# Where the first head pair's later keys and its values are loaded, in a projection, attention and convolution kernel

## The diff under test

In the last pass only key chunks 0, 1 and 2 are loaded, one a step, with the first queries and the first row of maxima as before. Value chunks 0 to 2 and key chunk 3 are issued when SyncE enters the attention. In the first tile key chunk c (4 to 7) and value chunk c - 1 follow once 4 (c - 3) blocks of the tile are scored, and value chunk 7 last.

```diff
                     if s == LAST_PASS + 3:
                         sp.wait_ge(aa_stored, 16 * NCH)
                         sp.wait_ge(k_ext_set, 3)
-                        for c in range(NCH // 2):
-                            load_k(sp, 0, c)
+                        load_k(sp, 0, 0)
                     if s == LAST_PASS + 4:
                         load_q(sp, 0, 0, 0)
-                        for c in range(NCH // 2, NCH):
-                            load_k(sp, 0, c)
+                        load_k(sp, 0, 1)
                     if s == LAST_PASS + 5:
                         sp.wait_ge(q_ext_set, 3)
                         load_r(sp, 0)
-                        for slot in range(2):
-                            sp.wait_ge(v_stored[slot], 16 * 2 * NCH)
-                        for c in range(NCH // 2):
-                            load_v(sp, 0, c)
-                    if s == LAST_PASS + 6:
-                        for c in range(NCH // 2, NCH):
-                            load_v(sp, 0, c)
+                        load_k(sp, 0, 2)
                 store_squares(QK_STEPS - 1)
...
                 sp.wait_ge(aa_full_stored, 16 * CT * NCH)
                 sp.wait_ge(aa_stored, 16 * CT * NCH)
+                for slot in range(2):
+                    sp.wait_ge(v_stored[slot], 16 * 2 * NCH)
+
+                for c in range(3):
+                    load_v(sp, 0, c)
+                load_k(sp, 0, 3)
                 for tile in range(TILES):
...
                     if tile >= 2:
                         store(tile - 2)
+                    if tile == 0:
+
+                        for c in range(4, NCH):
+                            wait(sp, scores_ready, 2 * 4 * (c - 3))
+                            load_k(sp, 0, c)
+                            load_v(sp, 0, c - 1)
+                        load_v(sp, 0, NCH - 1)
                     if t == NCH - 2 and pair + 1 < HEADS // 2:
```

## The computation

```python
x = x + conv(groupnorm(x))          # layer 0: attention
x = x + conv1(groupnorm(x))         # layer 1: 63-tap circular filter over channels

def conv(fmap):
    q, k, v = (to_tokens(conv1x1(fmap, w, gain)) for w in (wq, wk, wv))   # [8, 4096, 64]
    AA = sum(q * q, axis=-1)
    sim = -(AA[:, :, None] + AA[:, None, :] - 2 * q @ k.T) * scale
    return conv1x1(softmax(sim) @ v, wo, gain_out)
```

## Baseline

| what | us |
|---|---|
| median of 3 runs (2655.06 to 2656.1) | 2655.11 |
| the profiled execution, its time | 2656.28 |
| its span | 2654.4 |
| TensorE (PE) matmuls busy | 2564.0 (97%) |
| VectorE / ScalarE / GpSimd busy | 1872.5 / 1312.5 / 1924.1 |
| attention's first matmul starts at | 349.74 |
| first tile, from its first query load to the next tile's | 68.1 |
| later tiles without loads of keys or values | 66.2 |

### Its profile

One profiled execution on the slowest core, in us unless ns is written; L12 is line 12 of the kernel. 1 busy time (PEld: TensorE's weight loads), 2 busy tenths in 40 slices (PEclk: granted clock), 3 DMA queues, 4 the chain that ended last, 5 costly groups with the idle time before them and its releaser, 6 DMA issues. The chain is left out here.

```text
span 2654.4 us, 45760 instructions
## 1 busy us (share of the span) xinstructions
PE 2564.0 (97%) x16296; PEld 1689.2 (64%) x16296; DVE 1872.5 (71%) x2687; ACT 1312.5 (49%) x2427; POOL 1924.1 (72%) x1097
## 2 busy tenths in 40 slices
PE   4999989999999999999999999999999999999597
PEld 3888756666666666666666666666666666665385
DVE  5356457877877777777777777777777777870367
ACT  2344445555555555555555555555555555555213
POOL 1022358888877898888888988898888898888204
PEclk9999989999999999999999999999999999999798
DMA  5374655555566655555776555556765555555543
GB/s 189 92 224 165 231 138 107 119 116 116 115 141 168 152 120 113 117 121 117 148 172 155 118 118 117 112 123 145 170 151 117 116 123 117 116 112 108 172 143 127
DMA packets 192059, 361.10 MB, mean 136 GB/s; under 512 B 50402, under 2 KB 71584, under 8 KB 191840
## 3 DMA queue, kind: packets, MB, share of 16 engines
q0 software_dynamic: 55296, 201.35, 37.2%
q1 hardware_dynamic: 136544, 156.90, 18.2%
HBM read 97.48 MB, written 59.24 MB: 59 GB/s over the span
## 5 line engine op out<-in xcount | busy, mean ns | idle before, releaser
L215 DVE SCALAR_TENSOR_TENSOR p_run_max<-p_ring,p_aa_col,p_run_max 128x512 f32<-128x512 f32 x1720 | 1146.8, 743 | 341.8 <-PE p_ring L827 341.8
L935 ACT ACTIVATE p_probs_a<-p_scores 128x512 f32<-128x512 f32 x1536 | 826.4, 598 | 718.7 <-PE p_scores L880 688.3
L880 PE MATMUL p_scores<-p_q_hl,p_k_hl 64*128 64x512 f32 x6144 | 1157.4, 394 | 6.5 <-PEq L257 6.5
L1072 POOL TENSOR_TENSOR p_den_pool<-p_den_pool,p_probs_a 128x1024 f32<-128x1024 f32 x384 | 981.9, 2557 | 23.2
L880 PEld LDWEIGHTS p_scores<-p_q_hl,p_k_hl 64*128 64x128 f32 x6144 | 844.5, 185 | 145.4 <-issue 64.4
L880 PE MATMUL p_scores<-p_q_ext,p_k_ext 64*128 64x512 f32 x2048 | 700.4, 389 | 0.0
L890 PE MATMUL p_out<-p_probs_a,p_v 128*64 128x512 f32 x3072 | 685.8, 595 | 0.0
L827 PE MATMUL p_ring<-p_q_max,p_k_max 64*128 64x512 f32 x1780 | 677.5, 405 | 0.0
L1072 POOL TENSOR_TENSOR p_den_pool<-p_den_pool,p_probs_b 128x1024 f32<-128x1024 f32 x192 | 496.6, 2587 | 9.4
L890 PEld LDWEIGHTS p_out<-p_probs_a,p_v 128*64 128x64 f32 x3072 | 212.1, 137 | 413.3 <-issue 394.7
L1081 POOL DMA_DIRECT2D p_den_dma<-p_probs_a x288 | 252.5, 877 | 223.8 <-ACT p_probs_a L935 79.2
(11 more groups left out here) (129 smaller groups left out, 2038.0 us busy)
## 6 DMA issues: line engine op xcount, KB each, us to landing
p_den_dma<-p_probs_a POOLq DMA_DIRECT2D x320, 512.0 KB, 4.4
p_den_dma<-p_probs_b POOLq DMA_DIRECT2D x64, 512.0 KB, 4.6
q_scratch<-p_qk_st SPq DMA_DIRECT2D x32, 512.0 KB, 2.7
k_scratch<-p_qk_st SPq DMA_DIRECT2D x32, 512.0 KB, 3.0
p_k_hl<-k_scratch SPq DMA_DIRECT2D x32, 512.0 KB
p_q_hl<-q_scratch SPq DMA_DIRECT2D x32, 512.0 KB, 5.0
p_half<-x_in SPq DMA_DIRECT2D x8, 1024.0 KB, 11.4
v_scratch<-p_v_st SPq DMA_DIRECT2D x32, 256.0 KB, 2.2
```

Source lines behind the costliest of these rows:

```text
L215: return nc.vector.scalar_tensor_tensor(out=run_max[:, h, :], in0=scored, scalar=own, in1=run_max[:, h, :], op0=ALU.add, op1=ALU.max)
L880: last = nc.tensor.matmul(scores[:, jt % 2, h, :], weight, moving, start=(term == 0), stop=(term == 3))
L935: nc.scalar.activation(prob(jt)[:, h, :], scores[:, jt % 2, h, :], ACT.Exp, scale=0.25).then_inc(probs_ready, 1)
L1072: nc.gpsimd.tensor_tensor(den_pool[:, slot, :, :], before, prob(jt), ALU.add).then_inc(pool_added, 1)
```

## Timing with the edit

Run time stayed within half a per cent, down by 0.35%.

| | before | after |
|---|---|---|
| median, same chip (9 runs each) | 2656.35 us | 2647.43 us |
| lowest and highest | 2655.06 to 2658.05 | 2644.91 to 2652.99 |
| span of the profiled execution | 2654.4 | 2644.2 |
| attention's first matmul | 349.74 | 340.11 |

The ratio is 0.9965, 95% interval 0.9956 to 0.9974: the change makes the kernel faster by 0.35%, 9.3 us (8.9 us between the two medians).

The account below looks back on a forecast made before the run. Loads, not arithmetic, were taken to hold up the projections' last pass: 6.6 us of late stores plus 3.2 of tail, less 0.3 for disturbance, leaves 9.5; 2655.1 - 9.5 = 2645.6 us, range 2642.5 to 2649.5.

Parts of the forecast that it names:

- The stores held up behind the loads in SyncE's queue: Projections' last pass: SyncE's queue carries key and value chunks along with each step's stores, so ScalarE waits to reuse staging.
- The delay of the stores: Projections' last pass: the last store of queries, due at 333.9 us, left at 340.47; 6.6 us to be regained.
- The tail: After the last store of queries: the last row of squares waited 3.2 us for a small store's landing; all regained.
- the forecast 9.8: End of the projections: waits on stores should go, 6.6 us of late stores plus 3.2 us of tail.
- ScalarE's waits for stores: Projections' last pass: ScalarE lost 16.4 us in three waits for the previous step's store before reusing its staging tile.
- No cost in the first tile: Attention's first tile: the moved loads have room because TensorE bounds such tiles; only 0.3 us taken off for disturbance.
- The prediction's rival: First tile: TensorE stalls about 4 us at each of five late key chunks, 20 us, giving 2665 us; slower 0.03.

## Review

### Why the prediction was right in its size, and where its reasons were off

Forecast were 2645.6 us, 9.5 us less than before, in a range of 2642.5 to 2649.5; measured were 2647.43 us, 9.3 us less by the ratio.

**The main cause.** In the last pass of the projections the first pair's loads and the stores that each step waits for shared the 16 DMA engines, and the stores landed late: those of the queries took 6.5 us to land (median from 311 to 350 us), 3.1 us after the change. While the keys were loaded the engines were full: from 320 to 330 us they moved 407 GB/s. The two steps with four key chunks each asked for 3.1 and 3.7 MB (an estimate from the sizes of their transfers), where a step of 6.57 us at 407 GB/s holds 2.7. TensorE stood idle for 1.20 and 3.09 us between 324 and 336 us, and then ran for 6 us at half clock. The change takes 4.7 MB of loads (five key chunks of 512 KB, eight value chunks of 256 KB) out of the pass, so the stores land in time: the projections end 7.62 us earlier and attention starts 9.63 us earlier (340.11 instead of 349.74 us). The time fell by 9.3 us (ratio 0.9965, interval 0.9956 to 0.9974).

**Bytes, more than place, bursts or issues.** Start of attention and of the second tile's loads, one profiled execution each, and ratio to the kernel before:

| kernel | MB loaded in the pass beyond the change's | attention starts at | second tile's first load | ratio |
|---|---|---|---|---|
| before | 4.7 | 349.74 | 419.97 | 1 |
| all in the pass, spread evenly | 4.7 | 347.50 | 417.19 | 0.9989 |
| all in the pass, large loads on ScalarE's queue | 4.7 | 349.27 | 418.41 | 1.0 |
| keys in the pass, values late | 2.6 | 345.83 | 415.93 | 0.9984 |
| values in the pass, keys late | 2.1 | 344.58 | 413.63 | 0.9974 |
| the change, with as many small transfers as before | 0.65 | 341.07 | 410.21 | 0.9966 |
| the change | 0 | 340.11 | 410.26 | 0.9965 |

With the two rows that change the order or the queue alone left out, each megabyte is worth about 2 us at the start of attention: 3.91 us for the 2.1 MB of values, 5.16 for the 2.6 MB of keys, 9.63 for both. At 407 GB/s a megabyte takes the engines 2.5 us. Spreading the same bytes gained 2.2 us; a second queue 0.5. On the second queue, the Trainium skill says the same in "DMA: Bandwidth & Descriptors", section "Issuing engines are not separate DMA queues": transfers started by different engines run on the same 16 DMA engines and interleave, and starting them from several saves only the time of issue. The run with the loads on ScalarE's queue agrees (ratio 1.0; the stores of keys then took 6.6 us to land, 4.0 before, 2.7 with the change).

The start of attention does not tell all. The first tile took 69.05 us with the values alone put back, 69.14 with the small transfers, 70.15 after the change: the granted clock stayed at 0.50 for 3.0, 3.5 and 5.7 us from its first matmul. At the second tile's first load the small transfers have lost nothing (410.21 against 410.26), and the values put back cost 3.4 us, not 4.5.

**The stores held up behind the loads in SyncE's queue.** So the prediction told the cause. That the stores come late because of the loads was right; that sharing SyncE's queue is what matters was not. With the large loads on another queue the stores still landed late, and with as many small transfers ahead of them in SyncE's queue attention started only 1.0 us later than with the change.

**The delay of the stores, forecast at 6.6 us.** It was read from the stores of queries, which should have left every 6.59 us and slipped. After the change the last one leaves at 333.95 us, 6.52 us earlier: right.

**The tail, forecast at 3.2 us as a whole wait for a small store.** Behind the last store of queries the prediction took off all of ScalarE's wait for the landing of the last small store but one. The size was right by luck, as two other parts made it up. Only 2.0 of the 3.2 us went (1.2 us are left, as the small store still takes its time to land). Another 1.1 us were not in the forecast: from the last store of queries to the pass's last matmul took 2.35 us before, 1.25 after. Of these the clock made 0.85: the last eight matmuls, from the start of the first to that of the last, took 2.44 us before, when the first of them ran at half clock, and 1.59 after. The rest is that TensorE was one matmul further on when the store left. So 6.52 + 2.01 + 1.10 = 9.63 us against the forecast 9.8.

**ScalarE's waits for stores, 16.4 us, as the sign of what bounds the stage.** As a sign it was right, as a price it would have misled, had the sum been made from it. With the keys alone put back ScalarE still waited 15.8 us and attention started 3.9 us earlier than before; with the small transfers it waited 10.5 us and TensorE lost 1.0. The kernel lets TensorE work ahead through four accumulator banks, so that a wait of ScalarE reaches it only in part: before, two waits of 7.0 us left it idle for 1.20 and 3.09 us.

**No cost in the first tile, 0.3 us taken off.** From its first matmul to the next tile's first load the first tile took 70.15 us after and 70.23 before, with TensorE busy for all of 352 to 410 us. Two runs whose clock came back equally soon (3.5 and 3.6 us after attention's start) say the same: 69.14 us with the late loads of the change (the run with the small transfers) and 69.14 with none late (the large loads on ScalarE's queue). The prediction's rival, that TensorE stalls for about 4 us at each of the five late key chunks, did not come about. GpSimd's chain of accumulating transfers does wait longer for them in the tile (4.7 and 2.5 us, 2.7 before), off the path.

**What stays open.** The runs of one kernel differ by some microseconds. The interval of the kernel with late keys overlaps the changed kernel's and that of the kernel with late values, and the price per megabyte rests on one execution each; these differ by up to 0.8 us already at the last store of queries ahead of the loads (307.09 to 307.93). In the run with the second queue, ScalarE's time to issue its loads can have hidden a gain of some 1.8 us at most, against 9.3 us that the change brought. That full engines are the limit is shown for the keys only. With the values alone put back the engines moved 234 GB/s from 324 to 330 us and 312 from 330 to 336, and a store of queries still took 7.5 us to land; why, no run here shows.

### What to carry to other kernels

Before moving or spreading loads, add up the bytes of the stage, stores included, and set them against what the engines move when full: here, spread evenly, some 2.6 MB in a step of 6.57 us, 400 GB/s where the engines gave 405 to 410 when full. With so much asked of them, an even order gave back 2.2 of 9.6 us and a second queue 0.5; loading elsewhere gave all of it. Take the price from a transfer that leaves once a step and slips, not from the sum of an engine's waits. A consumer that needs its data chunk by chunk, in a stage bound by TensorE, took the loads here for nothing (a first tile of 70.15 us, 70.23 before).

### What the hardware showed that was not expected

In the kernel before, a stall of TensorE in the pass was paid twice. After 3.09 us of idleness within 330 to 336 us the granted clock fell to 0.50, and the next 6 us at 1.2 GHz held 14 matmuls, where 6 us at 2.4 GHz hold 28 or 29. The idleness of 1.20 us within 324 to 330 us had left it at 1.00. The shorter gap before attention (4.51 us instead of 6.53) did not keep the clock up: attention still starts at 0.50, for 5.7 us after the change and 6.2 before.
